# Attention scores: the product of queries and keys, 64 rows by 128 columns, cut into four of 64 rows by 32 columns

## The chip, the core and the metric

The kernel runs on one core of one Trainium2 chip. The metric is the device time of one execution in microseconds (us), read as a median of several runs. Engines are named as the profile names them: PE is the matmul engine and PEld its weight loads, DVE is VectorE, ACT is ScalarE, POOL is GpSimd, SP issues DMA.

## The reference, cut to what matters

Two layers run on x of 8 sequences by 512 tokens by 128 features: layer 0 is a gated scan followed by a mixture of experts, layer 1 is attention with relative positions followed by a mixture of experts. The change is in the attention of layer 1, which has 16 heads of 8 features:

```python
q = (x @ wq.T + bq).reshape(b, s, H, HD).transpose(0, 2, 1, 3)
k = (x @ wk.T + bk).reshape(b, s, H, HD).transpose(0, 2, 1, 3)
v = (x @ wv.T + bv).reshape(b, s, H, HD).transpose(0, 2, 1, 3)
scores = jnp.einsum('bhqd,bhkd->bhqk', q, k) * scale
rel = jnp.einsum('bhqd,hrd->bhqr', q, table)
idx = jnp.arange(s)[:, None] - jnp.arange(s)[None, :] + (s - 1)
rpe_scores = jnp.take_along_axis(rel, jnp.broadcast_to(idx[None, None], (b, H, s, s)), axis=-1)
attn = jax.nn.softmax(scores + rpe_scores, axis=-1)
ctx = jnp.einsum('bhqk,bhkd->bhqd', attn, v)
```

All data is 32-bit float.

## The kernel before, in words

The attention function works head by head. A head has 8 groups of queries (NG = 8), and two heads make one call of the inner function `pair`, so there are 16 heads x 8 = 128 groups. A group holds 4 blocks of 128 queries each (r = 0 to 3), and each block has its scores against 512 keys in one PSUM bank, `score_ps[r]`. The blocks are taken in the order TURN = (0, 2, 1, 3).

`score` writes a group's scores in two steps that add up in the same banks:

- L1277 computes the relative part. For each block r it issues four matmuls, one for each w = 0 to 3. Each has 32 contraction rows (`rows` = partitions 32 r to 32 r + 31) and 32 weight columns, and writes PSUM partitions 32 w to 32 w + 31. Sixteen such matmuls therefore sit on the sixteen 32 x 32 cells of the array.
- L1281 adds the product of queries and keys. For each block r it issues one matmul with 64 contraction rows (partitions 0 to 63 for r = 0 and 1, 64 to 127 for r = 2 and 3) and 128 weight columns. The weights are the spread queries `qs`, which are zero where the batch of the row is not that of the column; the moving operand is `ks`, 64 partitions by 512 keys. Blocks 0 and 2 stand on different halves of the rows, and so do blocks 1 and 3.

Every one of these matmuls is on 32-bit data, and the trace shows it as two passes, each with its own weight load and its own record.

`mix` (L1301) multiplies the turned probabilities of an earlier group with the values, with 128 rows by 16 columns at four column positions. `turn` (L1317) transposes the probabilities of the group before, 128 rows by 128 columns. PE's own program is the order: score of group G, mix of group G - 3, turn of group G - 1.

Outside PE, DVE takes the row maxima of a group's four blocks (`ntop`, L1402), ACT takes their exponentials (`prob`, L1359), and both copy turned blocks out of PSUM (`probT`, L1343). DVE waits on the semaphore `scores` for blocks 0 and 2 together (count 2) and then for blocks 1 and 3 (count 4). The next group's L1277 matmuls wait, block by block, on `prob_ready`, which ACT raises when a block's exponential has been taken and its bank is free. The same semaphore `scores` paces POOL's spreading of queries and SP's loads of later heads, by whole heads (32 counts a head).

Of the kernel before, what the change touches and what calls it, by code (L numbers as in the profile page):

```python
# [930 lines left out]
W4 = U // V4  # L931
GRP = 4
NG = NT // GRP
HALF = P // 2
# [5 lines left out]
class HeadOperands:  # L940


    TURN = (0, 2, 1, 3)
# [217 lines left out]
def attention(nc, d, keep, vals, heads, ctxT, invT, wo):  # L1161
# [3 lines left out]
    TURN = HeadOperands.TURN  # L1165
    BANK = (0, 1, 2, 0)
    BY_DVE = 1
    with ExitStack() as ctx:
        sb = lambda name, shape, dt=F32: ctx.enter_context(nc.sbuf_tensor(name, shape, dt))
        sem = lambda name: ctx.enter_context(nc.semaphore(name))  # L1170
        q, k, qs, qr, ks, tb = heads.q, heads.k, heads.qs, heads.qr, heads.ks, heads.tb
# [7 lines left out]
        score_ps = [ctx.enter_context(nc.psum_tensor(f"score{r}", [P, 512], F32)) for r in range(GRP)]  # L1179
        turned_ps = [ctx.enter_context(nc.psum_tensor(f"turned{i}", [P, 512], F32)) for i in range(3)]  # L1180
        mixed_ps = ctx.enter_context(nc.psum_tensor("mixed", [P, 512], F32))
        scores, top_ready, prob_ready, turned = sem("scores"), sem("top_ready"), sem("prob_ready"), sem("turned")
# [8 lines left out]
        def before(i, G):  # L1191

            return G >= 0 or i > 0
# [13 lines left out]
        @block.sync  # L1207
        def _(sp):
            sp.dma_start(bo[:, :], d["bo"].to_broadcast([P, P])).then_inc(bo_in, 16)
            sp.dma_start(wo[:, :], d["woT"]).then_inc(wo_in, 16)  # L1210
            heads.load_queries(sp, 1)
            heads.load_keys(sp, 1)
            heads.load_table(sp, d, 1)
            for h in range(HEADS):
                p = h % 2
                if h + 2 < HEADS:
                    sp.wait_ge(heads.spread, heads.SPREADS * (h + 1))
                    heads.load_queries(sp, h + 2)
                    sp.wait_ge(scores, GRP * NG * (h + 1))
                    heads.load_keys(sp, h + 2)  # L1220
                    heads.load_table(sp, d, h + 2)
                sp.wait_ge(taken, NG // 2 * (h + 1))
                store_context(sp, h)
                if h < HEADS - 1:
                    sp.wait_ge(inverted, NG // 2 * (h + 1))
                    store_sums(sp, h)
            for p in range(2):
                sp.wait_ge(head_out[p], 16 * OUT * HEADS // 2)
            sp.wait_ge(wo_in, 16)
# [28 lines left out]
        @block.tensor  # L1258
        def _(pe):
            mm = nc.tensor.matmul  # L1260

            def score(i, G):

                p, g = divmod(G, NG)
                n = i * GROUPS + G
                if g == 0:
                    pe.wait_ge(heads.table_in[p], heads.TABLES * (i + 1))
                    pe.wait_ge(heads.keys_in[p], heads.KEYS * (i + 1))
                    pe.wait_ge(heads.spread, heads.SPREADS * (2 * i + p + 1))
                for e, r in enumerate(TURN):  # L1270
                    if before(i, G - 1):
                        pe.wait_ge(prob_ready, GRP * (n - 1) + e + 1)
                    rows = slice(32 * r, 32 * r + 32)
                    c, o = divmod(GRP * g + r, 2)
                    for w in range(W4):
                        s = SEQ - 1 - 2 * U * c - o - 2 * V4 * w - 2 * (V4 - 1)
                        mm(score_ps[r][32 * w:32 * w + 32, :], qr[p][rows, w, g, :, :].rearrange("p b v -> p (b v)"),  # L1277
                           tb[p][rows, s:s + SEQ], start=True, stop=False)
                for r in TURN:
                    rows = slice(HALF * (r // 2), HALF * (r // 2) + HALF)  # L1280
                    mm(score_ps[r][:, :], qs[p][rows, r % 2, g, :, :, :].rearrange("p w b v -> p (w b v)"), ks[p][rows, :],  # L1281
                       start=False, stop=True).then_inc(scores, 1)

            def mix(i, G):

                bh = G % 2
                m = i * (GROUPS // 2) + G // 2
                p = G // NG % 2
                if G % NG == 0:
                    pe.wait_ge(v_head, 2 * i + G // NG + 1)  # L1290
                if bh == 0:
                    pe.wait_ge(placed_dve, 2 * BY_DVE * (m + 1))
                    pe.wait_ge(placed_act, 2 * (GRP - BY_DVE) * (m + 1))
                    if m > 0:
                        pe.wait_ge(taken, m)
                    else:
                        pe.wait_ge(mix_clear, 1)
                for j in range(JT):
                    for c in range(GRP):
                        b = bh * GRP + c  # L1300
                        last = mm(mixed_ps[32 * c:32 * c + SUMS, bh * P:(bh + 1) * P], vh[:, p, j, b, :],  # L1301
                                  probT[G // 2 % 2][:, j, :, :].rearrange("p t (w b v) -> p b (t w) v", w=W4, b=NB)[:, b, :, :],
                                  start=(j == 0), stop=(j == JT - 1))
                last.then_inc(mixed, 1)

            def turn(i, G):

                n = i * GROUPS + G
                pe.wait_ge(prob_ready, GRP * (n + 1))
                for e in range(GRP):  # L1310
                    if e == 0 and before(i, G - 1):
                        pe.wait_ge(placed_act, (GRP - BY_DVE) * n)
                        pe.wait_ge(placed_dve, BY_DVE * n)
                    if e == 3:
                        pe.wait_ge(placed_dve, BY_DVE * n + 1)
                    for j in range(JT):
                        last = nc.tensor.transpose(turned_ps[BANK[e]][:, j * P:(j + 1) * P],  # L1317
                                                   prob[G % 2][e][:, j * P:(j + 1) * P], ident[:, :])
                    last.then_inc(turned, 1)

            def pair(i):
                for G in range(GROUPS):
                    score(i, G)
                    if before(i, G - 3):
                        mix(i, G - 3)
                    if before(i, G - 1):
                        turn(i, G - 1)

            for i in range(HEADS // 2):
                pair(i)  # L1330
            done = HEADS // 2
            mix(done, -3)
            turn(done, -1)
            mix(done, -2)
            mix(done, -1)
# [734 lines left out]
```

## Time and profile before

| quantity | value |
|---|---|
| median of 3 runs | 1723.4 us (1720.51 to 1726.09) |
| profiled execution, first to last instruction (its span) | 1716.5 us |
| what lies around the span, against the median | 6.9 us |
| PE busy in the whole span | 1439.5 us (84%) |
| DVE, ACT, POOL busy | 77%, 55%, 34% |
| groups of attention | 128, between 632 and 1400 us of the span |

The profiled execution is one run; its own time is known here by its span alone. The profile's records of matmuls have modelled ends: a record's start is read from the trace, its end is not. A matmul's record includes the time for which it waits for its own weights.

### The profile page before, as it was taken

What the parts mean: (1) busy time and instruction counts of PE and PEld (TensorE: products, weight loads), DVE (VectorE), ACT (ScalarE), POOL (GpSimd) and SP (SyncE); (2) the same over time, 40 slices, a digit from 0 to 9 for tenths busy, and PEclk for the clock granted to TensorE, in tenths of its full rate; (3) what the DMA queues carried; (4) which work ended last, traced back from release to release, by engine and by line L of the source; (5) the groups of instructions that cost most, each with busy time, mean ns of one, the idle gap of its engine ahead of it and who ended that gap; (6) DMA issues with size and microseconds to landing.
All of it is one profiled execution on the core that took longest, in us unless ns stands there. A gap on an engine that the chain in (4) does not pass through costs nothing. (4 is left out here: it accounts for less than half of the span.)

```text
span 1716.5 us, 41766 instructions
## 1 busy us (share of the span) xinstructions
PE 1439.5 (84%) x15026; PEld 980.3 (57%) x15026; DVE 1324.3 (77%) x3652; ACT 952.4 (55%) x2207; POOL 588.5 (34%) x578
## 2 busy tenths in 40 slices
PE   4277877776799579999999999999999985889991
PEld 2266766676764235555555555555555545568870
DVE  6899999999879946666676766666676668749886
ACT  7655555555421326666666666666666654337660
POOL 0876765674103324212222211112222003373445
PEclk7688888888879789999999999999999996879995
DMA  2400000000000011211111111111111000128862
GB/s 75 141 2 1 1 1 1 1 1 1 13 1 1 19 19 29 33 31 31 32 30 31 30 25 26 28 31 32 31 31 31 5 14 9 49 82 247 248 165 90
DMA packets 150357, 71.53 MB, mean 42 GB/s; under 512 B 95234, under 2 KB 135700, under 8 KB 150164
## 3 DMA queue, kind: packets, MB, share of 16 engines
q1 hardware_dynamic: 143316, 60.42, 15.9%
q0 software_dynamic: 4096, 8.40, 1.7%
q8 instruction: 106, 1.74, 0.4%
q14 instruction: 87, 0.71, 0.1%
q10 hardware_dynamic: 2752, 0.26, 0.1%
HBM read 38.11 MB, written 18.35 MB: 33 GB/s over the span
## 5 line engine op out<-in xcount | busy, mean ns | idle before, releaser
L1402 DVE TENSOR_REDUCE ntop<-score 128x1 f32<-128x512 f32 x512 | 317.9, 683 | 252.3 <-PE score L1281 252.3
L1359 ACT ACTIVATE prob<-score,ntop 128x512 f32<-128x512 f32 x512 | 317.5, 687 | 269.3 <-DVE ntop L1402 269.3
L442 ACT ACTIVATE hist<-zp 128x168 f32<-128x168 f32 (+1 forms) x768 | 224.0, 313 | 171.5 <-DVE zp L408 170.9
L1317 PE MATMUL turned<-ident,prob 128*128 128x128 f32 x2048 | 268.5, 280 | 1.8 <-DVE probT L1343 1.8
L495 PEld LDWEIGHTS py<-hist,diagC 128*128 128x128 f32 x2048 | 258.1, 211 | 0.0
L495 PE MATMUL py<-hist,diagC 128*128 128x128 f32 x2048 | 257.8, 293 | 0.0
L1281 PE MATMUL score<-ks,qs 64*128 64x512 f32 x1024 | 255.6, 618 | 0.0
L1317 PEld LDWEIGHTS turned<-ident,prob 128*128 128x128 f32 x2048 | 218.9, 141 | 49.2 <-issue 28.1
L463 POOL TENSOR_TENSOR xb<-xc,Bm 128x1024 f32<-128x1024 f32 x128 | 244.7, 1948 | 1.3
L403 DVE TENSOR_TENSOR gp<-hist,Ap 128x168 f32<-128x168 f32 (+1 forms) x768 | 229.5, 328 | 14.8 <-POOL xb L463 14.8
L408 DVE TENSOR_TENSOR zp<-gp,xb 128x168 f32<-128x168 f32 (+1 forms) x768 | 232.8, 332 | 0.0
L1343 ACT COPY probT<-turned 128x512 f32<-128x512 f32 x384 | 198.4, 594 | 1.2 <-PE turned L1317 1.2
L1281 PEld LDWEIGHTS score<-ks,qs 64*128 64x128 f32 x1024 | 88.6, 187 | 169.0 <-issue 169.0
L1006 POOL TENSOR_TENSOR qr<-rel_q,own_shift 128x256 f32<-128x256 f32 x62 | 36.5, 619 | 402.5 <-PE score L1281 373.0
L1277 PE MATMUL score<-tb,qr 32*32 32x512 f32 x4096 | 148.6, 603 | 10.1 <-PEq L1037 9.7
L1301 PEld LDWEIGHTS mixed<-probT,vh 128*16 128x16 f32 x4096 | 100.7, 96 | 95.8 <-issue 95.8
L1301 PE MATMUL mixed<-probT,vh 128*16 128x128 f32 x4096 | 136.4, 274 | 0.7 <-issue 0.7
L1013 POOL TENSOR_TENSOR qs<-key_q,own_batch 128x256 f32<-128x256 f32 x124 | 92.6, 789 | 76.6 <-DMA key_q<-q_sb 76.6
L1389 DVE RECIPROCAL inv<-cm 128x256 f32<-128x256 f32 x64 | 111.5, 1743 | 0.0
L1680 POOL DMA_INDIRECT got<-sorted_y,pos x64 | 63.2, 987 | 76.7 <-DMA sorted_y<-ysb 57.8
L1343 DVE COPY probT<-turned 128x512 f32<-128x512 f32 x128 | 88.5, 691 | 0.1
L1671 POOL DMA_INDIRECT sorted_h<-hz,pos x64 | 63.2, 987 | 55.9 <-DVE pos L1804 36.7
(310 smaller groups left out, 1605.2 us busy)
## 6 DMA issues: line engine op xcount, KB each, us to landing
w<-in_ew SPq DMA_DIRECT2D x46, 320.0 KB, 3.4
tb<-in_table SPq DMA_DIRECT2D x64, 127.1 KB
sorted_h<-nought SPq DMA_DIRECT2D x2, 2944.0 KB, 17.2
xs<-sorted_h SPq DMA_DIRECT2D x46, 128.0 KB, 3.7
sorted_y<-ysb SPq DMA_DIRECT2D x46, 128.0 KB, 3.6
ks<-k_sb SPq DMA_DIRECT2D x32, 128.0 KB
key_q<-q_sb SPq DMA_DIRECT2D x248, 8.0 KB
rel_q<-q_sb SPq DMA_DIRECT2D x248, 8.0 KB
```

What stands on the lines that cost most here:

```text
L403: v.tensor_tensor(g[:, lo:hi], prev[:, lo:hi], Ap[:, lo:hi], ALU.mult).then_inc(decayed, 1)
L408: v.tensor_tensor(zp[j][:, 0:hi - lo], g[:, lo:hi], xb[:, par, u, lo:hi], ALU.add)\
L442: nc.scalar.activation(hist[:, par, u, lo:hi], zp[j][:, 0:hi - lo], ACT.Tanh)\
L463: nc.gpsimd.tensor_tensor(xb[:, par, u:u + XB_STEPS, :].rearrange("p u (s b) -> p u s b", b=NB), xc[:, par, u * NB:(u + XB_STEPS) * NB].re ...
L495: last = mm(py[par][:, 0:P], diagC[:, s, :], hist[:, par, :, s * NB:(s + 1) * NB], start=False, stop=(s == NS - 1))
L1277: mm(score_ps[r][32 * w:32 * w + 32, :], qr[p][rows, w, g, :, :].rearrange("p b v -> p (b v)"), tb[p][rows, s:s + SEQ], start=True, stop=F ...
L1281: mm(score_ps[r][:, :], qs[p][rows, r % 2, g, :, :, :].rearrange("p w b v -> p (w b v)"), ks[p][rows, :], start=False, stop=True).then_inc ...
L1301: last = mm(mixed_ps[32 * c:32 * c + SUMS, bh * P:(bh + 1) * P], vh[:, p, j, b, :], probT[G // 2 % 2][:, j, :, :].rearrange("p t (w b v) - ...
L1317: last = nc.tensor.transpose(turned_ps[BANK[e]][:, j * P:(j + 1) * P], prob[G % 2][e][:, j * P:(j + 1) * P], ident[:, :])
L1343: copy(probT[G // 2 % 2][:, :, G % 2 * GRP + TURN[e], :], turned_ps[BANK[e]][:, :].rearrange("p (j t) -> p j t", j=JT))\
L1359: nc.scalar.activation(prob[G % 2][e][:, :], score_ps[r][:, :], ACT.Exp, bias=ntop[:, G % 2, e:e + 1]).then_inc(prob_ready, 1)
L1402: v.tensor_reduce(ntop[:, G % 2, e:e + 1], score_ps[r][:, :], AX.X, ALU.max, negate=True)\
```

## The change

Each L1281 matmul of 64 rows by 128 columns is replaced by four of 64 rows by 32 columns, each of which writes its own 32 PSUM partitions. The order becomes: blocks 0 and 2 first, and for each column position w the matmul of the one and then that of the other; then blocks 1 and 3 in the same way. The semaphore `scores` is raised by 2 at the last matmul of a pair of blocks, where before each block's matmul raised it by 1. The operands, the sums and the banks are the same.

```diff
-                for r in TURN:
-                    rows = slice(HALF * (r // 2), HALF * (r // 2) + HALF)
-                    mm(score_ps[r][:, :], qs[p][rows, r % 2, g, :, :, :].rearrange("p w b v -> p (w b v)"), ks[p][rows, :],
-                       start=False, stop=True).then_inc(scores, 1)
+                for pair_of in (TURN[0:2], TURN[2:4]):
+                    for w in range(W4):
+                        for r in pair_of:
+                            rows = slice(HALF * (r // 2), HALF * (r // 2) + HALF)
+                            last = mm(score_ps[r][32 * w:32 * w + 32, :],
+                                      qs[p][rows, r % 2, g, w, :, :].rearrange("p b v -> p (b v)"), ks[p][rows, :],
+                                      start=False, stop=True)
+                    last.then_inc(scores, 2)
```

## Rows read from the trace of the kernel before

**Rows 1.** Busy time by stretch; columns: stretch, length, PE, PEld, DVE, ACT, POOL, clock, DMA.

```profile
640.00:1360.00 720.00, 718.22 (x10469) 407.52 (x10458) 486.83 (x716) 469.44 (x837) 140.69 (x204) 1.00 0.18 29
```

**Rows 2.** The page's costliest groups, the two score lines on PE.

```profile
L1281 PE MATMUL score<-ks,qs 64*128 64x512 f32 x1024 | 255.6, 618 | 0.0
...
L1277 PE MATMUL score<-tb,qr 32*32 32x512 f32 x4096 | 148.6, 603 | 10.1 <-PEq L1037 9.7
```

**Rows 3.** Timeline of PE, one whole group and the next one's start; columns: start, length.

```profile
1000.26 1.14 PE L1277 MATMUL score<-tb,qr 32*32 32x512 f32 x32
1001.34 1.99 PE L1281 MATMUL score<-ks,qs 64*128 64x512 f32 x8
1003.25 1.07 PE L1301 MATMUL mixed<-probT,vh 128*16 128x128 f32 x32
1004.25 2.10 PE L1317 MATMUL turned<-ident,prob 128*128 128x128 f32 x16
1006.28 1.14 PE L1277 MATMUL score<-tb,qr 32*32 32x512 f32 x32
```

**Rows 4.** Timeline of PE, 32 groups later.

```profile
1192.66 1.14 PE L1277 MATMUL score<-tb,qr 32*32 32x512 f32 x32
```

**Rows 5.** Timeline of ACT, the exponentials of the same group.

```profile
1003.26 2.48 ACT L1359 ACTIVATE prob<-score,ntop 128x512 f32<-128x512 f32 x4 [2.09 <-DVE ntop L1402]
```

**Rows 6.** Timeline of PE's weight loads in the same group.

```profile
1001.33 0.30 PEld L1281 LDWEIGHTS score<-ks,qs 64*128 64x128 f32 x4 [0.84 <-issue]
1001.87 0.19 PEld L1281 LDWEIGHTS score<-ks,qs 64*128 64x128 f32 x2 [0.23 <-issue]
1002.30 0.19 PEld L1281 LDWEIGHTS score<-ks,qs 64*128 64x128 f32 x2 [0.23 <-issue]
1003.25 0.79 PEld L1301 LDWEIGHTS mixed<-probT,vh 128*16 128x16 f32 x32 [0.76 <-issue]
```

**Rows 7.** L1281 in this group; count, duration in ns, shortest/median/longest.

```profile
L1281 PEld LDWEIGHTS score<-ks,qs x8: 182/186/187, 1001.3 to 1002.3; 64*128 64x128 f32 x8
L1281 PE MATMUL score<-ks,qs x8: 589/589/693, 1001.3 to 1002.7; 64*128 64x512 f32 x8
```

**Rows 8.** L1277 in this group; columns as in rows 7.

```profile
L1277 PEld LDWEIGHTS score<-tb,qr x32: 101/102/104, 1000.3 to 1000.4; 32*32 32x32 f32 x32
L1277 PE MATMUL score<-tb,qr x32: 587/600/612, 1000.3 to 1000.8; 32*32 32x512 f32 x32
```

**Rows 9.** L1277 by short stretches; in brackets the records running then, PE and PEld.

```profile
1000.25:1000.30 0.05, 0.04 (x6) 0.04 (x8) 1.00 0.21 15
1000.30:1000.35 0.05, 0.05 (x13) 0.05 (x23) 1.00 0.20 15
1000.35:1000.40 0.05, 0.05 (x16) 0.05 (x32) 1.00 0.22 16
1000.40:1000.70 0.30, 0.30 (x16) 0.10 (x25) 1.00 0.17 11
1000.70:1000.75 0.05, 0.05 (x21) 0.00 (x0) 1.00 0.00 0
1000.75:1000.80 0.05, 0.05 (x29) 0.00 (x0) 1.00 0.00 0
1000.80:1000.85 0.05, 0.05 (x32) 0.00 (x0) 1.00 0.15 10
```

**Rows 10.** L1301 by short stretches; columns as in rows 9.

```profile
1003.25:1003.28 0.03, 0.03 (x4) 0.03 (x7) 1.00 0.22 16
1003.28:1003.36 0.08, 0.08 (x4) 0.08 (x8) 1.00 0.20 14
1003.36:1003.40 0.04, 0.04 (x8) 0.04 (x9) 1.00 0.23 17
```

**Rows 11.** Timeline of PE in the last experts; row cuts of 9 and 128.

```profile
1494.09 0.49 PE L1972 MATMUL pz<-w_shared,a 128*128 128x128 f32 x2
1494.51 0.48 PE L1971 MATMUL pz<-b,cwT 9*128 9x128 f32 x2
1494.92 0.49 PE L1972 MATMUL pz<-w_shared,a 128*128 128x128 f32 x2
```

**Rows 12.** Timeline of PE's weight loads at the end of rows 11.

```profile
1494.92 0.30 PEld L1972 LDWEIGHTS pz<-w_shared,a 128*128 128x128 f32 x2
1495.14 0.19 PEld L1948 LDWEIGHTS pz<-hTz,w_shared 128*128 128x128 f32 x1
```

**Rows 13.** Timeline, after attention's last group; PE's program had stood before it.

```profile
1406.89 1.58 PEld L1301 LDWEIGHTS mixed<-probT,vh 128*16 128x16 f32 x60 [0.93 <-issue]
1406.92 1.72 PE L1301 MATMUL mixed<-probT,vh 128*16 128x128 f32 x56 [0.72 <-issue]
```

## The prediction

> **What bounds the kernel now.** I read the busy times of the attention stage first, then the two score lines among the costliest groups, then PE's timeline over one group, then the durations and starts of the score matmuls one by one.
>
> In the stage PE is busy for 718 of 720 us, at the full granted clock, while DVE and ACT stand at about two thirds [rows 1]. One group takes 6.02 us from start to start, and 32 groups take 1192.66 - 1000.26 = 192.40 us, 6.012 each [rows 3, 4]. The four steps follow one another with no wait for another engine. The L1281 step that is cut runs from its first weight load at 1001.33 to the first load of the next step at 1003.25, 1.92 us [rows 6]. The page's 255.6 us for L1281 [rows 2] is 128 times 2.0 us, so this step is a third of the attention. It lies on the path that sets the end, and 1 ns less in it is 128 ns less in the kernel.
>
> The other engines don't bind. The group's four exponentials end at 1003.26 + 2.48 = 1005.74, and the next group's first matmul, which needs the first of them, starts at 1006.28 [rows 3, 5]. So 0.54 us of slack is left even for the last one, and shortening a group by less than that goes through to the end.
>
> **How the 1.92 us is made up.** The first load pair starts at 1001.33. A first-pass matmul's record is 693 ns and a steady one's 589 [rows 7]: the first pass waits 104 ns for weights of 128 columns. Four rounds follow, each with two matmuls on the two halves of the rows. Later rounds start 0.43 us apart, as the load pairs at 1001.87 and 1002.30 show [rows 6], because their weights were loaded behind the running round. Then PE empties: the last round starts at about 1002.73, streams until about 1003.16, and the next step's load starts at 1003.25, 0.09 us later. Sum: 0.104 + 0.007 (start of the second half) + 4 x 0.428 + 0.09 = 1.91, against 1.92 read.
>
> **The change, part by part.**
>
> *Columns streamed.* Before, 4 matmuls in 2 passes are 8 passes of 512 columns on 2 row halves: 4 rounds. After, 16 matmuls in 2 passes are 32 passes on 8 tiles (2 row halves by 4 column positions): again 4 rounds of 0.428, if the eight run side by side. L1277 shows that tiles do: its 32 passes on sixteen tiles need 1001.33 - 1000.26 = 1.07 us, which is two rounds, a load and an emptying. All sixteen first passes have started by 1000.40 and none of the second before 1000.70 [rows 9], so a second pass that waits for its tile does not hold up matmuls behind it. L1301 does the same on four column positions that share all rows, several rounds deep [rows 10]. The data moved into the array at a time is that of L1277. Cost: 0.
>
> *First weight load.* It is no longer 128 columns but 32. The nearest rows for 32 columns are L1277's: 612 ns for the first pass and 587 for a later one, so 25 ns are exposed [rows 8]. From 104 to 25 is -79 ns a group. The other end is that four loads onto the same rows go one after the other, which would be 104 again for the last tile, 0 gain. I take 25, since L1277 too loads four column positions of the same rows in turn, and all 32 of its loads last 101 to 104 ns.
>
> *Staggered starts.* Tiles start one after another. L1277's starts go by 7 or 8 in 50 ns [rows 9], about 6.7 ns each. The last of eight tiles starts 7 x 6.7 = 47 ns behind the first, where the last of two started 7 behind: +40 ns. This is not repeated in later rounds, because each tile follows its own earlier pass; L1277's second passes have the same spread as its first. The end of the step is that of the last tile, so the 40 ns count in full.
>
> The Trainium skill ("TensorE: Matmul & The Clock Gate", Measured speedup vs the span model) puts the start of each further tile at about 4 ns. By that the stagger would cost 6 x 4 = 24 ns and the group would gain 55, an estimate of 7.0 us in all. The trace differs, and I go by its 6.7.
>
> *Emptying at the two borders.* The cut before (32 x 32) and after (128 rows by 32 columns) now share the column width with L1281, and only the row cut changes. Does PE still empty? At each of the four borders of a group the next step starts about 0.07 us ahead of the modelled end of the last one, for example 1001.34 against 1000.26 + 1.14 = 1001.40 [rows 3]. In the experts, where matmuls of 9 and of 128 rows alternate with 128 columns in both, the figure is the same: 1494.51 against 1494.58, 1494.92 against 1494.99 [rows 11]. Where the cut stays, the next load starts 0.27 ahead: 1495.14 against 1495.41 [rows 12]. So a change of rows alone empties PE too. I take no change; if it did not empty, up to 0.09 us is gained at each border.
>
> *More instructions.* A group has 88 matmul records today (32 + 8 + 32 + 16) [rows 3] and 112 after. The queue fills while the step before runs, so this costs nothing while PE's program keeps ahead. It can: after a wait that had stopped the program itself, 56 matmuls went through in 1.72 us [rows 13], at most 31 ns each, and 112 x 31 ns = 3.5 us is well under 6.
>
> *Semaphore.* DVE waits for blocks 0 and 2 together as before, and the first pair ends after two rounds of four, as before; it comes earlier by the same 39 ns. Counts per group stay 4, so POOL and SP see no other step. Nothing new is queued behind a wait.
>
> **Sum.** -79 + 40 = -39 ns a group, times 128 groups = -5.0 us. The profiled span of 1716.5 becomes 1711.5; with the 6.9 us that lie between it and the median of 1723.4 the time is 1718.4 us. The ends of the two uncertain prices are a stagger of 6.3 to 7.1 ns a tile (-5.3 to -4.7 us), and exposed loads from 25 to 104 ns (-5.0 to +5.1 us).
>
> **Rivals.**
>
> 1. *No gain* (1 in 10). Loads onto the same 64 rows go in turn, so the fourth column position waits as long as 128 columns do now, and the stagger comes on top: 0 to +5.1 us, 1723 to 1728. Against it are L1277's equal loads [rows 8]; for it, that no row shows 64 rows by 32 columns.
>
> 2. *PE doesn't empty at one border or both* (9 in 100), since the column width stays. That is a further 128 x 0.09 = 11.5 us for each: 1707, or 1695. Against it are rows 11.
>
> 3. *Slower: the eight tiles don't all run side by side* (7 in 100). The two row halves alternate within each column position, and a second pass that waits at the head of the queue could hold back the next tile. One extra round is 0.428 x 128 = 54.8 us: 1718.4 + 54.8 = 1773. It decides as soon as the step loses more than 39 ns, a tenth of a round. Against it are rows 9 and 10; for it, that neither has row halves alternating inside a column position.
>
> 4. *Slower: PE's program becomes the bound* (4 in 100). It would from 5.97 us / 112 = 53 ns a matmul record on. The most that today's pace allows is 6.012 / 88 = 68 ns, by which a group would last 7.65 us, +210 us in all: 1933. Against it are the 31 ns of rows 13. The Trainium skill (the same page, "Wait — 56ns, not 53.3ns?") has a decode path with about 62 ns per matmul, which would bind when the array's work is shorter. By that figure a group would last 6.94 us, an estimate of +119 us; the 31 ns speak against that path here.
>
> **How the numbers follow.** The forecast holds 70 in 100. From no change, some 0.3% (5.2 us) can be told in this kernel, whose three runs differ by 5.6 us, and the forecast of -5.0 stands right at that bound. Its own range, with half that spread on either side, is about 1715.5 to 1721.5, so its chance is split: 33 faster, 35 same, 2 slower. Rival 1 adds 8 same and 2 slower, rival 2 adds 9 faster, rivals 3 and 4 add 11 slower. In all: faster 42, same 43, slower 15. The range reaches up to rival 1's end (1728, where I cut 1 us) and down to one border of rival 2 (1707); both borders of rival 2, and rivals 3 and 4, some 15 in 100, lie outside.
>
> **What would show it.** If I am right: weight loads of 64 x 32 last about 100 ns and the first eight matmul records of a group are some 25 ns longer than the rest; eight starts lie within 0.05 us; rounds stay 0.43 apart; from the first load of the step to the first load of L1301 it takes 1.88 us instead of 1.92; and a group takes 5.97 us. Rival 1 shows as loads or first passes that grow with the column position, rival 2 as loads that start more than 0.1 us ahead of the modelled end before them, rival 3 as more than four rounds, rival 4 as PE idle between matmuls with nothing to wait for. The prediction is wrong if the step's length moves by anything other than some 40 ns, or if the step shortens and the group does not.

## The result, and the profile after

The changed kernel takes 1726.0 us against 1722.7 us for the kernel before (medians of 20 runs each). One run of the changed kernel took 3500 us, in the slow state, and is left out of the ratio. The ratio is 1.0026, with a 95% interval of 1.0013 to 1.0038 (that of the two medians is 1.0019): a little slower, by 2 to 6.5 us, where 5.0 us less had been forecast. Two further comparisons of the unedited change, below, gave 1.0026 and 1.0022.

The profiled execution of the changed kernel is one of its longest (a span of 1735.2 us), so the spans of the two profiles are not to be compared as a whole. The groups of the attention are, because they repeat 128 times. The product's line is now L1283, and the lines behind it have moved by 4. Its groups on the page, which answer to [rows 2]:

```profile
L1283 PE MATMUL score<-ks,qs 64*32 64x512 f32 x4096 | 259.7, 602 | 0.0
...
L1283 PEld LDWEIGHTS score<-ks,qs 64*32 64x32 f32 x4096 | 84.1, 106 | 165.9 <-issue 165.9
```

PE's busy time in the product rose from 255.6 to 259.7 us. About half of these 4.1 us are the first two groups' products, which took 3.66 and 3.64 us at the lower clock in this execution and 3.21 and 1.99 in that of the kernel before; the other half is spread over all groups. The timeline of PE over one group and 32 groups later, against [rows 3, 4]:

```profile
999.08 1.14 PE L1277 MATMUL score<-tb,qr 32*32 32x512 f32 x32
1000.15 2.00 PE L1283 MATMUL score<-ks,qs 64*32 64x512 f32 x32
1002.08 1.07 PE L1305 MATMUL mixed<-probT,vh 128*16 128x128 f32 x32
1003.08 2.10 PE L1321 MATMUL turned<-ident,prob 128*128 128x128 f32 x16
...
1191.93 1.14 PE L1277 MATMUL score<-tb,qr 32*32 32x512 f32 x32
```

The product's step lasts 1002.08 - 1000.15 = 1.93 us where it lasted 1.92, and 32 groups take 1191.93 - 999.08 = 192.85 us, 6.027 each where they took 6.012. So a group is longer by 14 ns, 1.8 us in all. Nothing else in a group has moved. The weight loads of the same group, against [rows 6]:

```profile
1000.15 0.24 PEld L1283 LDWEIGHTS score<-ks,qs 64*32 64x32 f32 x16 [0.84 <-issue]
1000.61 0.21 PEld L1283 LDWEIGHTS score<-ks,qs 64*32 64x32 f32 x8 [0.22 <-issue]
1001.03 0.21 PEld L1283 LDWEIGHTS score<-ks,qs 64*32 64x32 f32 x8 [0.22 <-issue]
```

The rounds are there, four of them, 0.42 to 0.43 us apart, with eight tiles in each. The durations, against [rows 7]:

```profile
L1283 PEld LDWEIGHTS score<-ks,qs x32: 102/106/107, 1000.1 to 1001.1; 64*32 64x32 f32 x32
L1283 PE MATMUL score<-ks,qs x32: 589/589/613, 1000.2 to 1001.6; 64*32 64x512 f32 x32
```

A first pass waits 613 - 589 = 24 ns for its weights, as forecast. What went otherwise is seen in short stretches at the start of the step (in brackets the records running, PE and PEld):

```profile
1000.14:1000.17 0.03, 0.02 (x2) 0.02 (x3) 1.00 0.00 0
1000.17:1000.20 0.03, 0.03 (x4) 0.03 (x7) 1.00 0.00 0
1000.20:1000.23 0.03, 0.03 (x6) 0.03 (x10) 1.00 0.00 0
1000.23:1000.26 0.03, 0.03 (x8) 0.03 (x14) 1.00 0.00 0
```

Two tiles start at once, and then two more in each 30 ns. In [rows 9] it is 7 or 8 starts in 50 ns. The single starts in the trace, as medians over the groups, are 2, 8, 23, 40, 57, 73, 90 and 107 ns after the first load. The last of eight tiles starts 105 ns behind the first, where 47 had been forecast, and the spread stays through all four rounds to the end of the step.

### The profile page after: what moved, and what is told of

Read it like the earlier page. It is cut to its first block and busy times, and to the rows that moved or that the text cites. A ratio compares the mean times of both kernels' runs of the same rounds, so it can differ in the third digit from the quotient of the medians.

```text
span 1735.2 us, 47910 instructions
## 1 busy us (share of the span) xinstructions
PE 1455.2 (84%) x18098; PEld 985.3 (57%) x18098; DVE 1325.9 (76%) x3652; ACT 954.2 (55%) x2207; POOL 589.9 (34%) x578
## 5 line engine op out<-in xcount | busy, mean ns | idle before, releaser
L495 PEld LDWEIGHTS py<-hist,diagC 128*128 128x128 f32 x2048 | 262.9, 214 | 0.0
L495 PE MATMUL py<-hist,diagC 128*128 128x128 f32 x2048 | 262.7, 297 | 0.0
L1283 PE MATMUL score<-ks,qs 64*32 64x512 f32 x4096 | 259.7, 602 | 0.0
L1283 PEld LDWEIGHTS score<-ks,qs 64*32 64x32 f32 x4096 | 84.1, 106 | 165.9 <-issue 165.9
L1277 PE MATMUL score<-tb,qr 32*32 32x512 f32 x4096 | 149.0, 603 | 9.6 <-PEq L1037 9.6
```

What stands on the lines that cost most here:

```text
L495: last = mm(py[par][:, 0:P], diagC[:, s, :], hist[:, par, :, s * NB:(s + 1) * NB], start=False, stop=(s == NS - 1))
L1283: last = mm(score_ps[r][32 * w:32 * w + 32, :], qs[p][rows, r % 2, g, w, :, :].rearrange("p b v -> p (b v)"), ks[p][rows, :], start=False, ...
```

## The experiments

The first runs ask whether order or shape sets the starts so far apart, the next ones which of three further theories is right, and the last what the step does not explain.

**The order of the tiles.** Within a pair, all column positions of one block come first and then those of the other.

```diff
-                    for w in range(W4):
-                        for r in pair_of:
+                    for r in pair_of:
+                        for w in range(W4):
```

> The changed kernel with one edit: within a pair of blocks, the four column positions of the first block come first and then the four of the second, where the change alternates the two row halves at each column position. In the changed kernel the first two of eight tiles start 6.7 ns apart and the others about 16.7, so the last starts 104 ns behind the first and the L1283 step takes 1.933 us from its first load to the next step's. Theory 1: alternating the row halves costs the extra 10 ns a start. Then all starts go by 6.7 ns as in L1277, the step takes 1.88 us, a group 5.97, and the kernel is 5 us faster than the one before the change (ratio about 0.997). Theory 2: a tile of 64 rows by 32 columns starts every 16.7 ns whatever the order. Then the step stays at 1.93 us, a group at 6.03, and the kernel is some 2 us slower than before (ratio about 1.001).

The ratio is 1.0024 (1.0009 to 1.0039). The starts by short stretches, and two groups of PE's timeline:

```profile
1000.12:1000.15 0.03, 0.02 (x2) 0.02 (x3) 1.00 0.00 0
1000.15:1000.18 0.03, 0.03 (x4) 0.03 (x7) 1.00 0.00 0
1000.18:1000.21 0.03, 0.03 (x6) 0.03 (x10) 1.00 0.00 0
1000.21:1000.24 0.03, 0.03 (x8) 0.03 (x14) 1.00 0.00 0
```

```profile
1006.16 2.00 PE L1283 MATMUL score<-ks,qs 64*32 64x512 f32 x32
1008.09 0.63 PE L1305 MATMUL mixed<-probT,vh 128*16 128x128 f32 x16
```

The counts are those of the change and the step takes 1.93 us. Theory 1, that alternating row halves costs time, falls here.

**Alternating rows in the relative part.** The kernel before, with the sixteen L1277 matmuls in the other order.

```diff
-                for e, r in enumerate(TURN):
-                    if before(i, G - 1):
-                        pe.wait_ge(prob_ready, GRP * (n - 1) + e + 1)
-                    rows = slice(32 * r, 32 * r + 32)
-                    c, o = divmod(GRP * g + r, 2)
-                    for w in range(W4):
+                if before(i, G - 1):
+                    pe.wait_ge(prob_ready, GRP * n)
+                for w in range(W4):
+                    for r in TURN:
+                        rows = slice(32 * r, 32 * r + 32)
+                        c, o = divmod(GRP * g + r, 2)
```

> The kernel before the change, with the order of its sixteen L1277 matmuls turned: column position outside, row group inside, so that each start is on another row group than the one before it. All four blocks' banks are waited for ahead of the first matmul. L1281 stays as before the change. Theory 1 (changing row groups costs 10 ns a start): the sixteen starts spread over 0.25 us in place of 0.10 and the L1277 step grows from 1.07 to 1.22 us, a group from 6.01 to 6.16. Theory 2 (it is the shape 64 by 32): the sixteen starts stay within 0.10 us, and the step stays at 1.07 us, the group at 6.01.

One execution, 1723.3 us, with a group of 6.013 us. The starts of L1277:

```profile
1003.35:1003.40 0.05, 0.04 (x6) 0.04 (x9) 1.00 0.21 15
1003.40:1003.45 0.05, 0.05 (x14) 0.05 (x24) 1.00 0.21 15
1003.45:1003.50 0.05, 0.05 (x16) 0.05 (x32) 1.00 0.21 15
```

All sixteen start within 0.10 us in this order too, which confirms that order is not the cause.

**Two of 64 columns.**

```diff
-                    for w in range(W4):
+                    for w in range(0, W4, 2):
                         for r in pair_of:
                             rows = slice(HALF * (r // 2), HALF * (r // 2) + HALF)
-                            last = mm(score_ps[r][32 * w:32 * w + 32, :],
-                                      qs[p][rows, r % 2, g, w, :, :].rearrange("p b v -> p (b v)"), ks[p][rows, :],
+                            last = mm(score_ps[r][32 * w:32 * w + 64, :],
+                                      qs[p][rows, r % 2, g, w:w + 2, :, :].rearrange("p w b v -> p (w b v)"), ks[p][rows, :],
```

> The changed kernel with two products of 64 rows by 64 columns in place of four by 32, the row halves still alternating. Both theories have the first weights exposed for about 52 ns (half of the 104 ns of 128 columns). Theory 1 (alternating halves): the second start comes 7 ns after the first, the third and fourth 15 to 17 after the one before, 39 ns in all; the step is 0.052 + 0.039 + 1.715 + 0.089 = 1.895 us, a group 5.99, ratio about 0.998. Theory 2 (the shape 64 by 32 alone): four starts 6.7 apart, 20 ns; the step is 1.876 us, a group 5.97, ratio about 0.997.

The ratio is 0.9986 (0.9971 to 1.0001). One group's product and the next group's start 33 groups after the first:

```profile
1002.34 1.14 PE L1277 MATMUL score<-tb,qr 32*32 32x512 f32 x32
1003.41 1.96 PE L1283 MATMUL score<-ks,qs 64*64 64x512 f32 x16
1005.31 1.07 PE L1305 MATMUL mixed<-probT,vh 128*16 128x128 f32 x32
...
1200.00 1.14 PE L1277 MATMUL score<-tb,qr 32*32 32x512 f32 x32
```

The group is (1200.00 - 1002.34) / 33 = 5.990 us, the figure expected for starts of 7, 15 and 17 ns. Its four starts lie at 2, 8, 24 and 40 ns. So 64 columns start as 32 do: the spacing goes by the place in the sequence, not by width.

**The change again.** No edit.

> The changed kernel again, unedited, for a second profile. In the first one the step of 16 ns a group more explains 2.0 us of the whole, and three other places differ: the scan ahead of the attention (2.3 us), the first two groups at the lower clock (1.8 us) and the last experts (13 us). If these belong to the change they come again, and the group takes 6.03 us; if they belong to one execution, they differ here, the group takes 6.03 us all the same, and the ratio to the kernel before is 1.001 to 1.003.

The ratio is 1.0026 (1.0012 to 1.004), the step 1.934 us, the group 6.03. The first groups came at the higher clock here, so the 1.8 us there belong to an execution; the scan took 632.6 us, as before the change. The last experts were long again, and the section on the hardware comes back to them.

**Product first.** The two steps of a group exchange places, with the semaphore behind the relative part.

```diff
+                for a, pair_of in enumerate((TURN[0:2], TURN[2:4])):
+                    if before(i, G - 1):
+                        pe.wait_ge(prob_ready, GRP * (n - 1) + 2 * a + 2)
+                    for w in range(W4):
+                        for r in pair_of:
...
+                               start=True, stop=False)
                 for e, r in enumerate(TURN):
-                    if before(i, G - 1):
-                        pe.wait_ge(prob_ready, GRP * (n - 1) + e + 1)
...
+                                  tb[p][rows, s:s + SEQ], start=False, stop=True)
+                    if e % 2:
+                        last.then_inc(scores, 2)
```

> The changed kernel with the two steps of a group exchanged: the 64 by 32 products of queries and keys come first, straight behind the transposes, and the sixteen relative matmuls of 32 by 32 after them. The sums are the same. Three theories of why the third and later tiles of the product start 16.7 ns apart, where those of the relative part start 6.7 apart. Theory A (64 rows): a tile of 64 rows starts so, wherever it stands. Then the product's starts are 7, then 16.7 apart as before, 105 ns in all, and the sixteen relative ones stay within 0.10 us. Theory B (supply): behind the sixteen relative matmuls only about two of the next step stand ready and the others are brought up at 16.7 ns each. Then the product, behind the transposes, starts by 6.7 ns (47 ns in all), and the relative ones, now behind it, are 7, then 16.7 apart, up to 0.25 us. Theory C (same moving data): tiles that stream the same keys start 16.7 apart; as theory A here. The group itself gets longer, since the first pair of blocks is complete only at the end of both steps.

One execution, 1826.7 us: with both pairs of blocks complete only at the end, DVE and ACT are late for the next group (PE's transposes wait 0.68 us in each group for a copy by DVE), and the group lasts 6.79 us. The starts are what was asked for. First the product, behind the transposes, and then the relative part, behind the product:

```profile
1001.84:1001.87 0.03, 0.02 (x3) 0.02 (x3) 1.00 0.19 13
1001.87:1001.90 0.03, 0.03 (x8) 0.03 (x12) 1.00 0.26 15
...
1003.72:1003.75 0.03, 0.02 (x3) 0.02 (x4) 1.00 0.22 16
1003.75:1003.78 0.03, 0.03 (x8) 0.03 (x12) 1.00 0.22 16
1003.78:1003.81 0.03, 0.03 (x11) 0.03 (x19) 1.00 0.23 17
1003.81:1003.84 0.03, 0.03 (x13) 0.03 (x24) 1.00 0.16 12
1003.84:1003.87 0.03, 0.03 (x14) 0.03 (x26) 1.00 0.22 16
1003.87:1003.90 0.03, 0.03 (x16) 0.03 (x22) 1.00 0.22 16
```

All eight tiles of the product start within 47 ns here, and the product's step takes 1.88 us, the length that had been forecast for the change. Now the relative matmuls are the ones that start late: ten by 6.7 ns, the other six 16.7 apart. Theory A (64 rows) and theory C (same data) fall, and theory B (supply) holds, with ten ready where it had expected two.

**Another moving operand.**

```diff
-                                      ... ks[p][rows, :],
+                                      ... tb[p][rows, 8 * w + 64 * r:8 * w + 64 * r + SEQ],
```

> The changed kernel with another moving operand in the product of queries and keys: 512 columns of the position table, at a different offset for each column position and block, in place of the keys that four tiles share. The scores are therefore not those of the reference; shapes and order are the same. Theory C (tiles that stream the same data start 16.7 ns apart): the eight starts go by 6.7, 47 ns in all, the step takes 1.88 us and the group 5.97. Theories A (64 rows) and B (supply): nothing changes, 105 ns, 1.93 and 6.03 us.

One execution, 1733.7 us. The starts are 2, 8, 23, 40, 57, 73, 90 and 107 ns, as in the change, and the group is 6.03 us: theory C falls a second time.

**All 128 rows**, on top of the blocks-outside order.

```diff
-                            rows = slice(HALF * (r // 2), HALF * (r // 2) + HALF)
+                            rows = slice(0, P)
```

> The changed kernel, blocks outside, with 128 contraction rows in place of 64 in each product of 32 columns. Each block's scores so take in the product of another block too and are not those of the reference. Only four tiles are left, so the step has eight rounds in place of four and the group grows by some 1.7 us. Theory A (64 rows): the first four starts go by 6.7 ns, 20 in all, as those of L1301 do. Theories B (supply) and C (same moving data): they are 7, then 16.7 apart, 40 ns in all.

One execution, 1921.8 us, 7.56 us a group, which is 1.5 us more than in the change where 1.7 had been expected. The four tiles:

```profile
1006.05:1006.08 0.03, 0.02 (x2) 0.02 (x2) 1.00 0.66 271
...
1006.09:1006.12 0.03, 0.03 (x4) 0.03 (x7) 1.00 0.33 136
```

Two start at once and two late; the first four weight loads stand at 1006.063, .069, .083 and .099. L1301's tiles, which also take all 128 rows (with 16 columns), start by 6.7 ns; here tiles of 128 rows are late, behind the sixteen.

**Half of the relative part.**

```diff
-                    for w in range(W4):
+                    for w in range(W4 // 2):
                         s = SEQ - 1 - 2 * U * c - o - 2 * V4 * w - 2 * (V4 - 1)
...
-                                      start=False, stop=True)
+                                      start=(w >= W4 // 2), stop=True)
```

> The changed kernel without half of the relative part: L1277 runs only column positions 0 and 1, eight matmuls in place of sixteen, so half of the scores lack the position term and are not those of the reference. Theory B (supply) now with a count: behind sixteen matmuls in progress 2 of the next step stood ready, behind eight 10 did, 18 in both. Behind the eight relative ones here all eight tiles of the product should stand ready: their starts go by 6.7 ns, 47 in all in place of 105, and the product's step takes 1.875 us in place of 1.933. If the 16.7 ns belong to the shape 64 by 32 standing behind 32 by 32, the starts stay at 105 ns and the step at 1.933.

One execution, 1717.0 us. The product's starts, and its step:

```profile
1004.09:1004.12 0.03, 0.01 (x3) 0.02 (x3) 1.00 0.21 14
1004.12:1004.15 0.03, 0.03 (x7) 0.03 (x10) 1.00 0.19 9
1004.15:1004.18 0.03, 0.03 (x8) 0.03 (x16) 1.00 0.03 1
```

```profile
1004.11 1.95 PE L1283 MATMUL score<-ks,qs 64*32 64x512 f32 x32
1005.98 1.07 PE L1305 MATMUL mixed<-probT,vh 128*16 128x128 f32 x32
```

Same shape, same place, same order as in the change; only eight matmuls are in progress ahead of it, not sixteen. The eight start within 47 ns and the step takes 1.877 us. With the exchanged steps this settles it: there, sixteen matmuls stood in front as in the change but only eight at a time were in progress; here, two rounds stand in front as in the change but with eight tiles. In both the late starts are gone from the product, so they come from how much is in progress in front.

**Two of 64 columns, blocks outside.** The edit of the order above on the run with 64 columns.

> Two products of 64 rows by 64 columns for each block, as in the earlier run, with the two halves of one block first and then those of the other. The earlier run had starts at 0, 7, 22 and 38 ns, a step of 1.894 us and a group of 5.989, 24 ns less than before the change, which is 3.0 us in all. The order didn't matter for the 32-column tiles, so by theories A, B and C alike it should not here: the same step and group, and a ratio of about 0.998 to the kernel before.

The group is 5.99 us and the step 1.89, as expected. The ratio is 1.0000 (0.9982 to 1.0018), not 0.998, though that lies on the edge of the interval. The 3.0 us of the groups are seen in the trace; that the kernel as a whole is faster with 64 columns is not shown, in neither of the two runs.

**What the step does not explain.** The kernel before was timed against itself, with one part of the change alone, and beside the change a third time. The part is the semaphore:

```diff
-                for r in TURN:
-                    rows = slice(HALF * (r // 2), HALF * (r // 2) + HALF)
-                    mm(...).then_inc(scores, 1)
+                for pair_of in (TURN[0:2], TURN[2:4]):
+                    for r in pair_of:
+                        rows = slice(HALF * (r // 2), HALF * (r // 2) + HALF)
+                        last = mm(...)
+                    last.then_inc(scores, 2)
```

> The kernel before the change, unedited, timed against itself. The change measured 1.0026 in two comparisons, while its step explains 2.0 us, 1.0012. If the comparison has no lean of its own, this ratio is 1.000 within 0.0015; if it leans to the slower side for whatever is timed against the kernel before, this one lies at 1.001 or above. The L1281 step takes 1.917 us and the group 6.013 in a second execution too.

> The kernel before the change with one part of the change alone: the semaphore for the scores is raised by 2 at the second block of a pair, in place of by 1 at each block; the matmuls stay 64 by 128. If this part costs nothing, the step stays at 1.917 us, the maxima start as before, and the ratio is 1.000. If a part of the 2 us that the step does not explain comes from it, the ratio is about 1.001.

> The changed kernel for the third time, beside the two runs of the kernel before on the same chip. If the 1.0026 stands, it is 1.0026 here while the kernel before against itself is 1.000, and about half of it lies outside of the groups. If only the step's 16 ns a group count, it is 1.0012. In both cases the step takes 1.933 us and the group 6.029.

Before against itself is 0.9991 (0.9979 to 1.0002), the semaphore alone 0.9995 (0.9984 to 1.0006), and the change 1.0022 (1.0008 to 1.0036). The comparison doesn't lean to the slower side, and the semaphore costs nothing that can be measured. The steps were 1.917, 1.917 and 1.933 us. In the change's third trace 33 groups again give 6.027 us each, in the second of the kernel before 6.013:

```profile
1003.84 1.14 PE L1277 MATMUL score<-tb,qr 32*32 32x512 f32 x32
...
1202.72 1.14 PE L1277 MATMUL score<-tb,qr 32*32 32x512 f32 x32
```

```profile
1002.51 1.14 PE L1277 MATMUL score<-tb,qr 32*32 32x512 f32 x32
...
1200.95 1.14 PE L1277 MATMUL score<-tb,qr 32*32 32x512 f32 x32
```

## Why the prediction was wrong

The step that failed is the one on *staggered starts*: "L1277's starts go by 7 or 8 in 50 ns [rows 9], about 6.7 ns each. The last of eight tiles starts 7 x 6.7 = 47 ns behind the first, where the last of two started 7 behind: +40 ns." It was +98 (105 behind, in place of 7). With the 80 ns saved at the first weights the sum is +18 ns a group instead of -39, and the step measured +16 (1.933 against 1.917). Over 128 groups the mis-sized term is 58 ns x 128 = 7.4 us, and it alone turns -5.0 us into +2.

The error lay in the choice of row. L1277's sixteen matmuls stand behind the transposes, of which one or two are in progress when PE empties. L1283 stands behind sixteen matmuls in progress. Where sixteen were in progress, 2 of the next step started at 6.7 ns spacing and the others 16.7 apart (six kernels, three shapes). Where eight were, 10 did (one kernel; the run with half of the relative part had only eight to start, and all eight did). 2 + 16 and 10 + 8 are both 18. That some 18 matmuls can be started or standing ready together, and that each further one is brought up in 16.7 ns, is an inference from these counts; that the number in progress decides is shown, by the exchanged steps and by the halved relative part.

*More instructions* failed for the same reason. It said that they cost nothing while PE's program keeps ahead, and took 31 ns a matmul record from [rows 13] as proof. That is true on the average of a group. At a border 16.7 ns a matmul is too slow: the first round of a step needs all its tiles at once, and what has not been brought up by then is late for all rounds. Rival 4 had named the program as a bound, but for the whole group and with a price of +210 us, not for six starts a step.

The other steps went as forecast. The columns streamed are four rounds, so rival 3 did not occur. The first weights cost 24 ns (25 forecast). The loads of 102 to 107 ns do not grow with the column position, and the first passes take 611 to 613 ns in all eight tiles, so rival 1's mechanism did not occur either, though its 1723 to 1728 us is where the time came out. That 1726.0 lies in the stated range is luck in this sense: the range reached up there for rival 1, and the time came there by another way. PE empties at both borders as before (the next step's first load is 0.07 us ahead of the modelled end, 1000.15 against 999.08 + 1.14 and 1002.08 against 1000.15 + 2.00), so rival 2 did not. What a group loses adds up over the attention: from the first group's start to the last one's it took 766.9 us with the change and 764.9 before, in the two executions whose first three groups took about 19 us.

One number of the sum was read wrongly without harm. The 6.9 us between the span and the median are not what lies around a span: in the second execution of the kernel before it is 1723.5 - 1721.4 = 2.1 us, so the first profiled execution was probably some 4.8 us shorter than the median. The forecast difference does not depend on it.

On the spacing the Trainium skill ("TensorE: Matmul & The Clock Gate", Measured speedup vs the span model) has about 4 ns a tile. The measured starts are 6.7 ns apart where the matmuls stood ready and 16.7 where they did not; in this kernel the measurement decides.

Not all of the +0.26% is explained. The groups give 1.8 to 2.0 us, 0.11%, and three comparisons of the change gave 0.22 to 0.26% with a lower bound of 0.08 to 0.13%. So about two microseconds are left, at the lower bounds almost none. Ahead of the attention the traces show no order: it starts at 632.2 and 632.7 us before the change, at 634.5, 632.6 and 633.6 after. Behind it they show one. From the start of the attention's last group to the end it takes 319.4, 322.0, 322.5 and 321.1 us in the four traces with 128 columns (the kernel before twice, the semaphore alone, the alternating relative part) and 321.2 and 321.9 in the two with 64, but 332.4, 332.7 and 323.9 in the three of the change, 322.9 with its blocks outside and 332.2 with the other moving operand. In all eleven the last experts' loop begins 132.5 to 133.5 us after the last group's start, so what is longer is this loop, whose code the change does not touch; leaving the three long ones aside, by some 2 us. The rest lies there as far as these traces show. Why the loop takes longer behind tiles of 32 columns stays open.

## What to carry to other kernels

Cutting a matmul into narrower tiles shortens the wait for the first weights (104 ns for 128 columns, 24 for 32) and lengthens the spread of the first starts, and the spread is what must be priced from the right row: one whose matmuls stand behind as many in progress as the new ones will. Where a full step of sixteen tiles stands in front, only two more were ready, so of the three cuts tried the step is shortest with few tiles after the first two: four tiles of 64 columns gave 1.89 us, two of 128 columns 1.92, and eight of 32 columns 1.93. That the whole kernel gains by it was not shown. Before believing a spacing from another line, look at the line ahead of it too.

## What the runs showed of the hardware that had not been expected

The two levels of PE's clock move whole microseconds between executions of one kernel. In the first groups of the attention the clock rises either before or after the second group's product; the first three groups take about 19 or 21 us accordingly, in the kernel before (19.3 and 21.0) as in the change (21.1, 19.2 and 20.7). The same happens at the start of the last experts. Busy time by stretch there (columns: stretch, length, PE, PEld, DVE, ACT, POOL, clock, DMA), first in the profile of the change, then in the second one of the kernel before:

```profile
1535.00:1545.00 10.00, 8.81 (x24) 6.68 (x25) 2.37 (x6) 2.37 (x6) 7.56 (x9) 0.50 0.37 116
1545.00:1555.00 10.00, 10.00 (x27) 6.91 (x26) 4.56 (x12) 3.25 (x8) 7.56 (x9) 0.50 0.36 114
1555.00:1565.00 10.00, 10.00 (x40) 8.61 (x40) 4.30 (x12) 4.61 (x12) 7.56 (x9) 0.67 0.26 85
```

```profile
1532.00:1542.00 10.00, 9.41 (x39) 7.21 (x40) 4.50 (x12) 3.72 (x10) 7.68 (x8) 0.79 0.49 150
1542.00:1552.00 10.00, 10.00 (x54) 8.30 (x54) 7.33 (x20) 6.76 (x19) 7.72 (x8) 1.00 0.42 122
1552.00:1562.00 10.00, 9.80 (x56) 8.40 (x56) 8.85 (x24) 7.20 (x21) 7.59 (x8) 1.00 0.94 263
```

In the change's profile PE works again from 1536.2 us on, after a wait for a DMA, and stays at the lower level (1.2 GHz, 0.50) for 25 us more although the profile has it busy throughout; the first 20 us have 51 matmul records against 93; from the start of the last group of the attention to the end it took 332.4 us, in the kernel before 322.0. That is the 10 us which made the change's profiled span so long. It came in two of three profiles of the change (332.4 and 332.7, the third 323.9) and in that with the other moving operand (332.2), and in neither of the kernel before (319.4 and 322.0). In these three the clock rose 159 us after the last group's start; in the third profile of the change and both of the kernel before it rose at 137 to 138, though PE's work began again at 132.5 to 133.5 us in all of them. Of the timed runs, 7 of 43 of the change and 5 of 105 of the kernel before lie above 1730 us. The code there is the same and such long runs occur with both kernels; that the change brings them more often is suggested by these counts and not shown.
